# Low halves of the attention outputs by a residual product on TensorE, and keys and queries transposed by DMA

## The diff under test

The outputs: each of the four value products of a group of heads has a bank of its own (4 to 7). After ScalarE has written the high half, TensorE adds minus PSCALE times that half to the bank (`negid` is the identity times -16384), and ScalarE evicts what is left as the low half; VectorE has no part in it. The projections: SyncE issues a transposing transfer from a slot of `hlr` straight into `q_sb` (one for a tile) or `k_sb` (two for a tile); TensorE's transposes and ScalarE's copies fall away. The key projection runs 2 iterations of 8 tiles in place of 4 of 4, VectorE's gate computation stands ahead of the sums of tile 4, the transposes of the gates follow the last key tile, and the loads of query and output weights are issued between the transposing transfers.

```diff
@@ -303,6 +305,16 @@
             load_w12(3, 1)
             sp.wait_ge(s_w3l, 1)
             load_w3(2, 0)
+
+            def k_transpose(r):
+
+                slot, h0, at = r % 4, (r % 2) * 4, (r // 2) * P
+                for l in range(2):
+                    sp.wait_ge(s_nl, r + 1)
+                    sp.dma_start_transpose(k_sb[:, h0:h0 + 4, l, at:at + P], hlr[:, slot, l, :]).then_inc(s_kT[slot], 16)
+
+            for r in range(2 * NST):
+                k_transpose(r)
             with sp.Fori(2, NE // 2) as i:
                 for s in range(2):
                     sp.wait_ge(s_w12l, 2 * i + s - 1)
...
@@ -314,13 +326,24 @@
             for s in range(2):
                 sp.wait_ge(s_w3l, NE - 1 + s)
                 load(s, wq[s], WG)
-            with sp.Fori(1, KVH // 2) as i:
-                for s in range(2):
-                    sp.wait_ge(s_wql, 4 * (2 * i + s - 1))
-                    load(s, wq[2 * i + s], WG)
-            for n in range(3):
-                sp.wait_ge(s_wql, 4 * (KVH + n - 1))
-                load(n % 2, wo[n], WG)
+            def q_transpose(n, t):
+
+                sp.wait_ge(s_nl, 2 * NST + NT * n + t + 1)
+                sp.dma_start_transpose(q_sb[:, NT * n + t, :, :].rearrange("p l (h q) -> p (l h) q", h=REP),
+                                       hlr[:, t, :, :].rearrange("p l x -> p (l x)")).then_inc(s_qT[t], 16)
+
+            def load_group(n):
+
+                sp.wait_ge(s_wql, 4 * (n - 1))
+                load(n % 2, wq[n] if n < KVH else wo[n - KVH], WG)
+
+            load_group(2)
+            load_group(3)
+            for n in range(KVH):
+                for t in range(NT):
+                    q_transpose(n, t)
+                if n + 4 < KVH + 3:
+                    load_group(n + 4)
 
             def prob_transpose(j, split):
 
...
@@ -392,12 +412,7 @@
                         last = v_products(hg, b, j, c)
                     last.then_inc(s_vp, 1)
 
-            def rms_phase(r0, iters, tiles, project, place, after_first=None, before_last=None, beside_last=None):
-
-                def transposed(r, j):
-                    pe.wait_ge(s_nl, r + 1)
-                    pe.wait_ge(s_trc, r + 1)
-                    transposes(hlr[:, j % 4, :, :], ps[6 + j % 2][:, :], place).then_inc(s_tr, 1)
+            def rms_phase(r0, iters, tiles, project, after_first=None):
 
                 def body(i, first):
                     for j in range(tiles):
@@ -405,27 +420,18 @@
                         if not first or j >= 4:
                             pe.wait_ge(s_nrm, r - 3)
                         project(i, j).then_inc(s_pj, 1)
-                        if not first or j >= 4:
-                            transposed(r - 4, j)
 
                 body(0, True)
                 if after_first:
                     after_first()
                 with pe.Fori(1, iters) as i:
                     body(i, False)
-                if before_last:
...
@@ -546,7 +547,6 @@
             pe.wait_ge(s_gl, 1)
             for t in range(NT):
                 three_products(pe, ps[t][:, :], [g[:, t * P:(t + 1) * P] for g in gatesT], b3, True, False)
-            pe.wait_ge(s_trc, 2 + 16)
             up(1, 1)
             down(0, 0)
             pe.wait_ge(s_hx, 1)
...
@@ -572,6 +572,8 @@
                 m, hh = divmod(j, REP)
                 if first and j < 4:
                     pe.wait_ge(s_nrm, 16 + NT * KVH - 3 + j)
+                if first and hh == 0:
+                    pe.wait_ge(s_qT[m], 16)
                 if not first or j >= 4:
                     pe.wait_ge(s_t, k - 3)
                 b = m // QT_PER_B
@@ -586,14 +588,19 @@
                     for h in range(REP):
                         pe.wait_ge(s_pT[h], 16 * (w + 1))
                     if wait_bank:
-                        pe.wait_ge(s_ol, w)
-                par = mw % 2
+                        pe.wait_ge(s_ol, w + 1)
                 last = three_products(
-                    pe, ps[6 + par][:, :],
+                    pe, ps[4 + mw][:, :],
                     [v_sb[:, (mw // QT_PER_B) * SC + c, l, bass.ds(gw * HD, HD)] for l in range(2)],
                     [pT[mw][:, :, l, c * P:(c + 1) * P] for l in range(2)], c == 0, c == SC - 1)
                 if c == SC - 1:
                     last.then_inc(s_pv, 1)
+
+            def residual(w, mw):
+
+                pe.wait_ge(s_oh, w + 1)
+                pe.matmul(ps[4 + mw][:, :], negid[:, :], q_sb[:, bass.ds(w, 1), 0, :],
+                          start=False, stop=True, skip_group_check=True).then_inc(s_or, 1)
 
             def attention(g, first):
                 for j in range(4 * REP):
@@ -601,6 +608,8 @@
                     m, c = divmod(j, REP)
                     if not first or j >= 4:
                         scores(g, j, k, first)
+                    if c == 2 and not first:
+                        residual(4 * g + m - 4, m)
                     if not first or m >= 3:
                         values(4 * g + m - 3, g if m >= 3 else g - 1, (m - 3) % 4, c, not first)
 
...
@@ -622,25 +631,33 @@
                 last.then_inc(s_od, 1)
 
 
-            rms_phase(16, 4, 2 * NT, q_project, hi_lo_major, beside_last=lambda j: scores(0, j, j, True))
+            rms_phase(16, 4, 2 * NT, q_project)
+            for h in range(4):
+                pe.wait_ge(s_kT[h], 16 * NST)
+            for j in range(4):
+                scores(0, j, j, True)
             attention(0, True)
-            pe.wait_ge(s_trc, 2 + 16 + NT * KVH)
+            for h in range(4):
+                pe.wait_ge(s_qT[h], 16 * KVH)
             with pe.Fori(1, KVH) as g:
                 attention(g, False)
             for w in (1, 2):
                 for c in range(SC):
                     values(4 * (KVH - 1) + w, KVH - 1, w, c)
+                residual(4 * (KVH - 1) + w - 1, w - 1)
             o_group(0, 0, True)
+            residual(4 * KVH - 2, 2)
             for c in range(SC):
                 values(4 * KVH - 1, KVH - 1, 3, c)
...
@@ -790,14 +807,11 @@
                         act.wait_ge(s_rr, r - 1)
                     act.activation(root[:, j % 2, :], ss[:, j % 2, :], ACT.Sqrt, bias=bias, scale=scale).then_inc(s_root, 1)
 
-                def hi(r, j, first):
+                def hi(r, i, j, first):
                     act.wait_ge(s_nrm, r + 1)
-                    act.wait_ge(s_tr, r + 1)
+                    if not first or j >= 4:
+                        act.wait_ge(s_T[j % 4], landed * (tiles // 4 * i + j // 4))
                     act.copy(hlr[:, j % 4, 0, :], f32r[:, 2 + j % 2, :]).then_inc(s_nh, 1)
-
-                def copied(i, j, r):
-                    act.wait_ge(s_tr, r + 5)
-                    copy_out(i, j, ps[6 + j % 2][:, :]).then_inc(s_trc, 1)
 
                 def body(i, first):
...
@@ -869,8 +867,10 @@
             act.dma_start(gates_dram, gateT[0:NE, :]).then_inc(s_gst, 16)
             act.wait_ge(s_gst, 16)
             for s in range(2):
+                act.wait_ge(s_kT[2 + s], 16 * NST)
                 gate_load(s, s)
             for s in range(2):
+                act.wait_ge(s_kT[s], 16 * NST)
                 expert(s, s)
             with act.Fori(1, NE // 2 - 1) as i:
                 for s in range(2):
...
@@ -907,7 +907,11 @@
 
             def o_hi(w, mw):
                 act.wait_ge(s_pv, w + 1)
-                act.activation(q_sb[:, bass.ds(w, 1), 0, :], ps[6 + mw % 2][:, :], ACT.Copy, scale=1.0 / PSCALE).then_inc(s_oh, 1)
+                act.activation(q_sb[:, bass.ds(w, 1), 0, :], ps[4 + mw][:, :], ACT.Copy, scale=1.0 / PSCALE).then_inc(s_oh, 1)
+
+            def o_lo(w, mw):
+                act.wait_ge(s_or, w + 1)
+                act.activation(q_sb[:, bass.ds(w, 1), 1, :], ps[4 + mw][:, :], ACT.Copy, scale=1.0 / PSCALE).then_inc(s_ol, 1)
 
             def attention(g, first):
                 for j in range(4 * REP):
@@ -917,16 +921,20 @@
                         exponentials(j, k)
                     if hh == 0 and not first:
                         o_hi(4 * g + m - 4, m)
-
-
-            rms_phase(16, 4, 2 * NT, 1.0 / 64, scs[:, 13:14], q_out, q_quarter,
-                      lambda j: exponentials(j, j))
+                    if hh == 3 and not first:
+                        o_lo(4 * g + m - 4, m)
+
+
+            rms_phase(16, 4, 2 * NT, 1.0 / 64, scs[:, 13:14], s_qT, 16, q_quarter)
+            for j in range(3):
...
@@ -1085,7 +1095,7 @@
                 summed, freed = k + 1, 4 * (k - j)
                 if not first:
                     summed, freed = pool.to_reg(summed), pool.to_reg(freed)
-                pool.wait_ge(s_nl, 16 + NT * KVH)
+                pool.wait_ge(s_qT[j], 16 * KVH)
                 pool.wait_ge(s_r0, summed)
                 if not first:
                     pool.wait_ge(s_pT[j], freed)
...
@@ -1174,6 +1184,7 @@
                                           op0=ALU.mult, op1=ALU.mult))
             dve.wait_ge(s_id, 4)
```

(6 more changed lines are left out.)

## The program it belongs to

```python
q = (hidden_states @ q_proj_w.T).reshape(B, Q, NUM_HEADS, HEAD_DIM).transpose(0, 2, 1, 3)
k = (cross_attention_states @ k_proj_w.T).reshape(B, KV, NUM_KV_HEADS, HEAD_DIM).transpose(0, 2, 1, 3)
v = (cross_attention_states @ v_proj_w.T).reshape(B, KV, NUM_KV_HEADS, HEAD_DIM).transpose(0, 2, 1, 3)
q = rmsnorm(q, q_norm_w)
k = rmsnorm(jnp.repeat(k, n_rep, axis=1), k_norm_w)
v = jnp.repeat(v, n_rep, axis=1)
scores = jnp.einsum('bhqd,bhkd->bhqk', q, k) * scale + attention_mask
attn = jax.nn.softmax(scores.astype(jnp.float32), axis=-1).astype(q.dtype)
out = jnp.einsum('bhqk,bhkd->bhqd', attn, v)
return out.transpose(0, 2, 1, 3).reshape(B, Q, NUM_HEADS * HEAD_DIM) @ o_proj_w.T
```

## Baseline

| what | value |
|---|---|
| time, median of three | 716.15 us |
| profiled execution: its own time, its span | 715.52 us, 713.7 us |
| busy: PE, DVE, ACT, POOL | 636.0, 456.5, 347.4, 412.9 us |
| granted TensorE clock, mean | 0.983 |
| PE waits, all of them, for DVE q_sb L1390 (the low half of an output) | 34.8 us, 28 times |
| DMA_TRANSPOSE pT<-hlr, issue to landing, median | 3.2 us |
| a transpose on TensorE (L357), one instruction | 219 ns, 512 of them |

### Its profile

One profiled execution on the slowest core, in us unless ns is written; L12 is line 12 of the kernel. 1 busy time (PEld: TensorE's weight loads), 2 busy tenths in 40 slices (PEclk: granted clock), 3 DMA queues, 4 the chain that ended last, 5 costly groups with the idle time before them and its releaser, 6 DMA issues.

```text
span 713.7 us, 12272 instructions
## 1 busy us (share of the span) xinstructions
PE 636.0 (89%) x3356; PEld 298.0 (42%) x3356; DVE 456.5 (64%) x1086; ACT 347.4 (49%) x706; POOL 412.9 (58%) x438
## 2 busy tenths in 40 slices
PE   5639999999999999999997778888888878999997
PEld 2214445444444444455553233333333333444453
DVE  5999886443444337544446999999999992000573
ACT  4415556533343323778777555565556552223122
POOL 4823233355455422677777878888888883538201
PEclk9959999999999999999999999999999999999999
DMA  8802000244444331121223998888888885134001
GB/s 328 336 0 74 1 0 0 91 133 147 132 124 138 120 133 60 60 104 74 90 86 93 168 166 163 161 162 162 162 162 161 162 162 121 59 118 176 1 1 60
DMA packets 149112, 83.04 MB, mean 116 GB/s; under 512 B 136762, under 2 KB 136890, under 8 KB 146141
## 3 DMA queue, kind: packets, MB, share of 16 engines
q1 hardware_dynamic: 146290, 77.90, 42.8%
q10 hardware_dynamic: 2795, 4.79, 2.2%
HBM read 48.03 MB, written 1.09 MB: 69 GB/s over the span
## 4 chain that ended last, share of the span: by engine, by line
PE 45%; DVE 20%; issue 17%; POOL 12%; DMA 2%; ACT 2%; DVEq 1%; POOLq 1%; SPq 0%; ACTq 0%
PE ps L263 15%; PE ps L265 14%; PE ps L264 14%; POOL hlr L1093 5%; POOL wsp L1013 4%; POOL hlr L1013 3%; DVE q_sb L1390 3%; DVE st L1136 1%; DVE f32r L1374 1%; PE ps L357 1%; DVE nw L1148 1%; DVE hlr L1385 1%; DVE nw L1147 1%; DVE f32r L1152 1%; DMA stage<-in_first_chunks 1%
## 5 line engine op out<-in xcount | busy, mean ns | idle before, releaser
L1013 POOL TENSOR_TENSOR wsp<-stage,wsp 128x512 f16<-128x512 f32 (+1 forms) x93 | 135.3, 1479 | 130.8 <-ACT wsp L744 68.5
L905 ACT ACTIVATE f32r<-f32r,mneg 128x512 f32<-128x512 f32 x128 | 92.4, 722 | 85.2 <-DVE mneg L1374 85.2
L1013 POOL TENSOR_TENSOR hlr<-f32r,hlr 128x512 f16<-128x512 f32 x52 | 61.2, 1178 | 100.0 <-ACT hlr L796 66.4
L1092 POOL TENSOR_SCALAR rinv<-rinv 128x1 f32<-128x1 f32 x128 | 83.1, 650 | 34.4 <-DVE rinv L1379 22.7
L1385 DVE SCALAR_TENSOR_TENSOR hlr<-f32r,rinv,hlr 128x512 f16<-128x512 f32 x128 | 95.6, 747 | 9.8 <-POOL hlr L1093 3.0
L1093 POOL TENSOR_SCALAR hlr<-f32r,rinv 128x512 f16<-128x512 f32 x128 | 92.7, 724 | 0.0
L1374 DVE CUSTOM_DVE_ANT_0 f32r<-ps,nmask 128x512 f32<-128x512 f32 x128 | 87.3, 683 | 0.0
L1293 DVE TENSOR_REDUCE ss<-f32r 128x4 f32<-128x512 f32 x48 | 32.9, 685 | 55.1 <-ACT f32r L785 55.0
L263 PE MATMUL ps<-q_sb 128*128 128x512 f16 x128 | 49.2, 385 | 9.0 <-POOL q_sb L1013 7.3
L1343 DVE SCALAR_TENSOR_TENSOR f32r<-ps,par,f32r 128x512 f32<-128x512 f32 x18 | 13.5, 751 | 66.3 <-PE ps L265 63.4
L263 PE MATMUL ps<-xT,wsp 128*128 128x512 f16 x144 | 55.3, 384 | 0.0
(11 more groups left out here) (228 smaller groups left out, 1361.8 us busy)
## 6 DMA issues: line engine op xcount, KB each, us to landing
stage<-in_moe SPq DMA_DIRECT2D x18, 512.0 KB, 3.5
stage<-in_wq SPq DMA_DIRECT2D x8, 1024.0 KB, 4.8
stage<-in_wo SPq DMA_DIRECT2D x8, 1024.0 KB, 4.8
stage<-in_moe SPq DMA_DIRECT2D x18, 256.0 KB, 3.2
hlr<-gates_dram ACTq DMA_DIRECT2D x18, 256.0 KB, 3.1
k_sb<-in_wkv SPq DMA_DIRECT2D x3, 1024.0 KB, 18.7
stage<-in_first_chunks SPq DMA_DIRECT2D x4, 512.0 KB, 6.1
q_sb<-in_ctx_nat SPq DMA_DIRECT2D x1, 2048.0 KB, 14.9
```

The costliest lines, as they stand in the source:

```text
L905: act.activation(f32r[:, j % 4, :], f32r[:, j % 4, :], ACT.Exp, bias=mneg[:, j % 4:j % 4 + 1], scale=-1.0, accum_out=psum_col[:, j % 4:j % ...
L1013: return pool.tensor_tensor(dst_lo, src, dst_hi, ALU.subtract)
L1092: pool.tensor_scalar(rinv[:, 1, j % 4:j % 4 + 1], rinv[:, 0, j % 4:j % 4 + 1], PSCALE, None, ALU.mult)
```

## Forecast, written ahead of the run

It took VectorE to set attention's pace and TensorE to fill the query projection. Gains of 18 us in attention, 10 in the query and 3 in the key projection sum to 31, from 716 to 685 us, range 672 to 701.

## On the chip

The edit saved 3.0% of the run time.

The changed kernel takes 695.67 us (median of 4 runs, 694.51 to 697.48) beside 717.03 us for the kernel before on the same chip: a ratio of 0.9704, 95% interval 0.9676 to 0.9732. It is faster by 21 us. The profiled execution took 695.37 us, its span is 693.2 us.

What follows compares the result with a forecast made beforehand.

Steps and rivals of the forecast that it cites:

- VectorE sets the pace of attention, 1.61 us a step.: Attention: VectorE, busy 76.9 of 80 us, bounds the 1.61 us a head; TensorE waits 34.8 us for its low halves.
- 1.38 us a step for each of four resources, so 1.47 in place of 1.61, and 18 us.: Attention: VectorE and DMA need about 1.37 us, TensorE 1.38; taking 1.47 saves 0.14 over 128 heads, 18 us.
- a guess for the crowding: Attention: four resources near 1.38 us will hardly reach that, so 1.47 us a head was taken.
- the loop of slots: Attention: the loop of four buffers through a 3.2 us transfer helps keep the pace above 1.38 us.
- Query projection: 0.44 us a tile off TensorE, 14 us, and 10 us net.: Query projection: dropping transposes saves 0.44 us on 32 tiles, 14 us; GpSimd bursts and later last transposes leave 10.
- the bursts that the prediction named: Query projection: GpSimd needs 53.2 us in 72, 2.25 a tile, but in bursts.
- Key projection: 7 us less 4, 3 us net.: Key projection: 0.44 us times 16 saves 7 us; VectorE's load and the experts' start, awaiting last transfers, take back 4.
- the rival: Projections and attention: transfers hold up buffers, SyncE cannot issue one every 1.4 us; about 738 us; slower given 0.05.
- The strongest way to the other side (738 us): Projection tiles take 3.5 us, 48 times 0.46 more, and attention stays at 1.61; about 738 us; slower given 0.05.
- The sum of 31 us: Whole kernel: attention 18, query projection 10 and key projection 3 us, from 716 to 685 us.

Runs made afterwards that it cites:

- the kernel with the attention part alone: Kernel before with only attention changed: four banks, residual product on TensorE, low half evicted by ScalarE; projections still transposed on TensorE: 700.09 us, ratio 0.9782.

## Afterwards

### Why the prediction was right in the total, and which terms were not

The main cause of the gain is that VectorE no longer writes the low halves of the attention outputs. With that part alone the kernel took 700.1 us, of 716.3; attention, from the first to the last of 128 masked maxima, went from 205.0 to 192.1 us. It is VectorE's time that was bought and not TensorE's waiting: with four banks and the low half still on VectorE, the wait went (34.8 us in all before) and attention stayed at 204.8 us.

*VectorE sets the pace of attention, 1.61 us a step.* A step is one head and 128 query rows. This is right for one step in four only. These are VectorE's instructions in the kernel before (start, us, engine, line): L1385 is the low half of the probabilities, once a step, L1390 the low half of an output, once in four steps, L1374 the masked maximum.

```profile
429.63 0.75 DVE L1385 SCALAR_TENSOR_TENSOR hlr<-f32r,rinv,hlr 128x512 f16<-128x512 f32 x1
...
430.30 0.68 DVE L1390 SCALAR_TENSOR_TENSOR q_sb<-ps,q_sb 128x512 f32 x1
...
430.90 0.68 DVE L1374 CUSTOM_DVE_ANT_0 f32r<-ps,nmask 128x512 f32<-128x512 f32 x1
...
431.58 0.73 DVE L1385 SCALAR_TENSOR_TENSOR hlr<-f32r,rinv,hlr 128x512 f16<-128x512 f32 x1
...
433.08 0.75 DVE L1385 SCALAR_TENSOR_TENSOR hlr<-f32r,rinv,hlr 128x512 f16<-128x512 f32 x1
```

From one L1385 to the next the step with the output's low half takes 1.95 us and the one after it 1.50. Over the whole of attention, the 28 steps with an L1390 between took 1.97 us on average, the 99 without one 1.51. In the changed kernel all 127 take 1.51 on average. So the change took 0.46 us from each of 28 steps, 12.9 us, which is attention's gain, and left the average of the others as it was.

*1.38 us a step for each of four resources, so 1.47 in place of 1.61, and 18 us.* Taking the low half off VectorE was right, the term too large: the pace became 1.51 us, and attention gave 12.7 us, with 1.8 more behind it that I had not counted (the last value product no longer waits 3.6 us for a bank). The step that failed is the division of busy time by all steps, with a guess for the crowding: the steps without an output's low half took 1.51 us before the change too, and neither VectorE's 1.37 nor the guessed 1.47 was in reach of this change. The prediction put what is left above 1.38 on four crowded resources and the loop of slots, and gave GpSimd no price of its own. What holds these steps is GpSimd, which VectorE's low half of the probabilities keeps from working beside it. With half of every transposing transfer left out the time stayed at 695.3 us; with GpSimd's small operation left out (the scaling of the inverse sum, one element in each partition, L1102) it fell to 685.9 us and attention to 1.44 us a step. These are GpSimd's instructions in the changed kernel, and then VectorE's, over the same four microseconds. Here VectorE's low half of the probabilities is L1396, its masked maximum L1385:

```profile
430.37 0.21 POOL L1102 TENSOR_SCALAR rinv<-rinv 128x1 f32<-128x1 f32 x1
430.55 1.16 POOL L1103 TENSOR_SCALAR hlr<-f32r,rinv 128x512 f16<-128x512 f32 x1
431.98 0.58 POOL L1102 TENSOR_SCALAR rinv<-rinv 128x1 f32<-128x1 f32 x1 [0.27 <-DVE rinv L1390]
432.53 0.69 POOL L1103 TENSOR_SCALAR hlr<-f32r,rinv 128x512 f16<-128x512 f32 x1
433.32 0.76 POOL L1102 TENSOR_SCALAR rinv<-rinv 128x1 f32<-128x1 f32 x1
434.05 0.69 POOL L1103 TENSOR_SCALAR hlr<-f32r,rinv 128x512 f16<-128x512 f32 x1
```

```profile
430.39 0.75 DVE L1396 SCALAR_TENSOR_TENSOR hlr<-f32r,rinv,hlr 128x512 f16<-128x512 f32 x1 [0.17 <-POOL hlr L1103]
431.06 0.68 DVE L1385 CUSTOM_DVE_ANT_0 f32r<-ps,nmask 128x512 f32<-128x512 f32 x1
...
431.74 0.75 DVE L1396 SCALAR_TENSOR_TENSOR hlr<-f32r,rinv,hlr 128x512 f16<-128x512 f32 x1
432.41 0.68 DVE L1385 CUSTOM_DVE_ANT_0 f32r<-ps,nmask 128x512 f32<-128x512 f32 x1
...
433.26 0.75 DVE L1396 SCALAR_TENSOR_TENSOR hlr<-f32r,rinv,hlr 128x512 f16<-128x512 f32 x1
...
434.78 0.75 DVE L1396 SCALAR_TENSOR_TENSOR hlr<-f32r,rinv,hlr 128x512 f16<-128x512 f32 x1
```

The small operation takes 0.21 us when nothing is in its way. Started inside VectorE's low half of the probabilities (L1396 here) it ends just after it: at 432.56, where L1396 ends at 432.49, and at 434.08, where L1396 ends at 434.01; as do all 89, of 128, that start inside one. When the small one slips through, at 430.37, the large one behind it (L1103, the high half) pays: 1.16 us in place of 0.69. The next L1396 needs that high half, so the two engines take turns. From 433.26 to 434.78 us one turn is 1.52 us: 0.75 of L1396, 0.69 of L1103 and 0.08 between them, while VectorE alone could go round in 1.35 (the masked maxima, L1385, at 431.06 and 432.41). Two busy shares, each with room, don't show this; the minimum and maximum of one instruction do. The Trainium skill, "SBUF — State Buffer", section "Who interferes with whom", states that a VectorE instruction with two SBUF inputs contends with a GpSimd instruction that reads SBUF, and calls the port pair that they share an exclusive lock. By that rule, the trace agrees: L1396 has two such inputs and holds GpSimd, while L1103 at 432.53 runs its 0.69 us beside L1385, which reads a PSUM bank.

*Query projection: 0.44 us a tile off TensorE, 14 us, and 10 us net.* 8.2 us. The tile went from 2.99 to 2.72 us, not to 2.6: TensorE was busy 57.7 us of 60 there and in all waited 2.8 us for GpSimd's low halves of the weights, the bursts that the prediction named, and 1.0 for VectorE. No engine's wait in that stage ended with a transposing transfer (DMA share 0.87), and the last of them cost nothing: 3.2 us between the last query tile and the first masked maximum, after 3.3 before, where I had taken off 2 us.

*Key projection: 7 us less 4, 3 us net.* Wrong in sign. The tiles gave 3.9 us, but the way from the last of them to the first expert's activation (the hand-over) grew from 10.5 to 17.8 us, so that, with 0.9 us won back in the experts, the part cost 2.5 us. The cause is the number of transfers: two for a tile, 32 in all, each 1.27 us to issue. From 96.1 us on SyncE issued them without a break, one every 1.3 us and so 2.6 us for a tile, which is what a tile took by then (2.59 us between GpSimd's low halves): it had no time to catch up. GpSimd was done with the last tile at 123.8 us, SyncE issued the last transfer 6 us later, at 129.7, and the first expert uses the slots that these transfers read. With one transfer of eight blocks for a tile the last went out as soon as its tile was done (125.1 and 125.2 us), the hand-over was 10.9 us and the kernel took 690.1 us. I had the issue time only in the rival, and for attention.

*The strongest way to the other side (738 us): transfers that hold up the buffers, and a SyncE that cannot pass one every 1.4 us.* It did not come: attention passed one every 1.51 us, and every 1.44 with GpSimd's small operation gone. In the key projection, with two transfers a tile, SyncE did fall behind, which the rival had looked for in attention.

The sum of 31 us stands against 21: 5 of the missing 10 us are attention's pace (18 against 12.7), 2 the query projection (10 against 8.2), 5.5 the key projection with its hand-over to the experts (3 against -2.5), less the 1.8 behind attention and small change. Every term was too large, and the one gain not counted made up little of it; the total came out in the upper part of the stated range of 672 to 701 us.

### What to carry to other kernels

Take work from the engine that is busiest in the stage, not from the wait that is longest in the list: TensorE's 34.8 us of waiting for a bank was worth 3 us, VectorE's 0.60 us once in four steps (430.30 to 430.90 us above) was worth 13. When work falls on some steps only, time the steps without it in the trace before: they show the pace that will be left, 1.51 us here. Before dividing busy time by steps, look whether an instruction's duration jumps between a low and a high value (0.21 and 0.76 us here); then look for another engine's instruction that it ends with: here VectorE kept GpSimd out, and their times added. And count transfers, not bytes, where one engine issues them all, above all ahead of a hand-over that waits for the last.

### What the runs showed of the hardware

- A small GpSimd operation (128 x 1) started within VectorE's operation on two SBUF inputs did not end before it: in the changed kernel 89 of 128 started so and ended 0.07 us after it, having taken up to 0.76 us, while the other 39 took 0.20 to 0.23 us. Taking the operation out saved 10 us.
- Issuing a transposing transfer took SyncE 1.23 us for eight blocks of 128 x 128, and for four 1.27 us in the key projection and 1.19 in attention (medians). From issue to landing it took 3.1 to 3.4 us for eight (4.2 in the query projection, beside the weight loads) and 2.4 to 2.5 for four. Halving what is transposed in attention halved the DMA share (0.93 to 0.44) and left the pace at 1.51 us a step.
- TensorE's granted clock was lower around the first expert. From 123.9 to 126.9 us the products started 0.43 us apart and not 0.22, which is the level of 1.2 GHz and not 2.4, after 2.7 us in which TensorE waited for the gates. The changed kernel has three stretches of 10 us with a mean of 0.83 there, all with gaps on TensorE; the kernel before has one, from 130 to 140 us, and the kernel with the attention part alone none from 120 to 150 us. The busy times of the three stretches of the changed kernel:

```profile
120.00:130.00 10.00, 7.35 (x27) 2.65 (x26) 3.98 (x10) 1.85 (x3) 2.67 (x3) 0.83 0.50 102
130.00:140.00 10.00, 7.50 (x27) 2.73 (x25) 3.28 (x2) 2.97 (x4) 2.12 (x1) 0.83 0.27 72
140.00:150.00 10.00, 8.57 (x34) 3.66 (x35) 4.78 (x4) 4.42 (x7) 4.44 (x3) 0.83 0.65 207
```

What of the longer hand-over is the clock's was not tried by itself; with one transfer for a key tile only one of the three stretches stayed at 0.83.
